# A graph-attention and expert layer on one core: the experts' first layer computed turned with its weights loaded per tile, ScalarE's order of copies and Gelus swapped, and the zeros of the sums stored during the sort

## The chip, the cores and the metric

The kernel runs on one core of a Trainium2 chip. Times are device microseconds (us) of one execution. The kernel before has a median of 1688.1 us over 3 runs (1687.31 to 1688.42). Engines are named TensorE (PE, its weight loads PEld), VectorE (DVE), ScalarE (ACT), GpSimd (POOL) and SyncE (SP, which here only issues transfers).

## The reference, cut to what matters

All inputs and outputs are float32. x is [3125, 256], with 50000 edges (src, dst) that carry 18 attributes each.

```python
h = layernorm(x)
x = x + gnn(h, edges)                 # 16 heads; softmax over the edges of a source node, sums per node
z = layernorm(x)                      # then, in the second half:
xn = layernorm(z) * gamma + beta
logits = xn @ Wr + br                 # 8 experts
top_vals, top_idx = top_k(logits, 2);  w = softmax(top_vals)
for e in range(8):
    h = gelu(xn @ W1[e] + b1[e])      # W1[e] is [256, 512], exact Gelu
    y += (h @ W2[e] + b2[e]) * w_full[..., e]    # W2[e] is [512, 256]; w_full is 0 for an expert not chosen
x = x + y
```

## The kernel before, in words

P is 128 rows, a block of nodes; there are NB = 25 blocks. One program per engine is written out by hand; engines meet through counting semaphores, and each engine, and SyncE's queue of transfers, works in program order. The stages follow each other:

1. **Start.** SyncE loads the indices, x, the projection's weights and the edge attributes, then fills the table of sorted edges with pads (41 stores of 360 KB, L432), loads all experts' W1 (L435, two transfers of 2 MB), then one small pad row of the attention weights (L439), stores zeros over the node sums (L443, 26 stores of 136 KB) and over the last rows of the query table (L444). Meanwhile VectorE and TensorE count the edges of each node (L711, L1444).
2. **Sort.** 49 batches of 1024 edges. For a batch VectorE works out each edge's place (L781 to L814), ScalarE and VectorE build its record, and GpSimd writes the records with 8 indirect transfers (L607). Woven into every second batch is one block of nodes: TensorE projects it (L1472), VectorE adds the bias (`projected`, L759 and L760), three bf16 parts are split off (`qkp`), and SyncE stores them to the key-value and query tables (L451 to L453) once `qkp3` is counted. `projected(t)` and ScalarE's `first_part(t)` wait for `kv_stored` to reach 48 t + 16, so that the stores of block t-1 have read their buffers; the 16 are those of the query table's zeros (L444). `after_sort` makes every engine wait for all scatters, all stores of the tables and all zeros (`cleared`).
3. **Attention**, 123 groups of 512 edges (about 630 to 1270 us). Its node sums are stored by SyncE. W2 is loaded in four parts along the way.
4. **Router**, 5 chunks of 5 blocks (to about 1397 us): sums are read back, x is updated and stored to the output, two experts are chosen per node, and GpSimd writes each node's row to the region of each of its experts (50 indirect transfers). b1 and b2 are loaded, each spread over all partitions.
5. **Experts.** NT = 57 tiles of 128 routed rows, with TR = 3 buffers of each kind; a tile belongs to one expert, whose number is read from `texp_i` into a register. The first 3 and last 3 tiles are written out, those between are a loop of 17 rounds of 3. For tile t: SyncE loads the rows `xt` (L533); TensorE turns them (`turn_tile`, 2 turns of 128x128); ScalarE copies them with gamma and beta (`copy_tile`, L1410); TensorE multiplies with W1 (`hidden`, L1689, 2 products of 512 columns, result [128 rows, 512]); VectorE adds b1 (`add_bias`, L1183); ScalarE takes Gelu (`gelu`, L1417); TensorE turns the result (`turn_hidden`, L1697, 4 turns) and VectorE copies it (`copy_hidden`, L1188); TensorE multiplies with W2 (`output`, L1705, 4 products of 256 columns); VectorE adds b2 and scales with the gate (L1194, L1197); GpSimd adds the tile to the output in memory (L669, an indirect transfer that accumulates, which waits for the stores of earlier tiles). A product in float32 is issued as two pairs of weight load and matmul, a turn as one.

TensorE's order in step t is `turn_hidden(t)`, `hidden(t+1)`, `turn_tile(t+2)`, `output(t)`; ScalarE's is `gelu(t+1)`, `copy_tile(t+2)`; VectorE's is `copy_hidden(t)`, `add_bias(t+1)`, `destine(t+2)`, `copy_results(t)`.

Of the kernel before, what the change touches and what calls it, by code (L numbers as in the profile page):

```python
# [5 lines left out]
P = 128  # L6
ALU = mybir.AluOpType
# [31 lines left out]
def gnn_ffn(nc, x, src, dst, edge_attr, Wqkv, bqkv, Wk_rpe, bk_rpe, Wq_rpe, bq_rpe,  # L39
# [13 lines left out]
    KD = DIM // P  # L53
# [78 lines left out]
    with ExitStack() as ctx:  # L132
# [5 lines left out]
        def sem(name):  # L138
# [13 lines left out]
        W1s = sb("W1s", [P, KD, NX * HID])  # L152
# [113 lines left out]
        b1s = sb("b1s", [P, NX * HID])  # L266
# [14 lines left out]
        dest = sb("dest", [P, NT], I32)  # L281

# [44 lines left out]
        hsum = [sb(f"hsum{n}", [P, HID]) for n in range(TR)]  # L327
        hid = [sb(f"hid{n}", [P, HID]) for n in range(TR)]
# [17 lines left out]
            zrows_ready sent0 xt_ready0 xt_ready1 xt_ready2 tx_done xt_copied more_ready gate_ready dest_ready h_done h_summed  # L346
            gelu_done th_done hT_copied y_done y_copied stored0 stored1 stored2 out_begun needs y_summed out_done
# [42 lines left out]
        def after_sort(engine):  # L390
# [5 lines left out]
            engine.wait_ge(S["kv_stored"], 48 * NB + 16)  # L396
            engine.wait_ge(S["cleared"], 16 * (NB + 1))
# [6 lines left out]
        def _(sp):  # L404
# [44 lines left out]
            with sp.Fori(0, NB - 1) as t:  # L449
# [3 lines left out]
                sp.dma_start(in_parts(q_dram[bass.ds(t * P, P), :]), qkp[:, :, 0:DH]).then_inc(S["kv_stored"], 16)  # L453
            sp.wait_ge(S["qkp3"], NB)
# [3 lines left out]

# [49 lines left out]
            sp.dma_start(b1s[:, :], b1.rearrange("e h -> (e h)").partition_broadcast(P)).then_inc(S["ex_w"], 16)  # L508
# [165 lines left out]
        def _(dve):  # L674
# [490 lines left out]
            dve.wait_ge(S["ex_w"], 16 * (KD + MH + 2))  # L1165
# [13 lines left out]
            def add_bias(t, k):  # L1179
                ex = expert_of(t)  # L1180
                dve.wait_ge(S["h_done"], t + 1)
                ge(dve, S["gelu_done"], t - TR + 1)
                V.tensor_tensor(hsum[k][:, :], bank[1 + k][:, :], b1s[:, bass.ds(ex * HID, HID)], ALU.add).then_inc(S["h_summed"], 1)  # L1183

            def copy_hidden(t, k):
                dve.wait_ge(S["th_done"], t + 1)
                ge(dve, S["y_done"], t - TR + 1)
                V.tensor_copy(hidT[k][:, :], bank[4][:, :]).then_inc(S["hT_copied"], 1)  # L1188

# [11 lines left out]
            add_bias(0, 0)  # L1201
# [546 lines left out]
```

## Time and profile before

| | |
|---|---|
| median of 3 runs | 1688.1 us (1687.31 to 1688.42) |
| profiled execution, its own time | 1685.55 us |
| its span | 1683.7 us |
| busy: PE, DVE, POOL, ACT | 1331.0, 1058.4, 1025.3, 682.1 us |
| start | 0 to about 88 us |
| sort | about 88 to 630 us |
| attention | about 630 to 1270 us |
| router | about 1270 to 1397 us |
| experts | 1398 us to the end |

The profile is of one execution. Its page has the busy time of each engine, then the span in 40 equal slices (of 42.1 us here) with a digit for the busy tenths, the granted clock of TensorE in tenths of full speed, and what the DMA engines moved. The chain of waits follows the work that ended last backwards from the end; a timeline lists an engine's instructions, merged where they follow each other, with the idle time ahead and what ended it.

### The profile page before, as it was taken

The numbers are of one execution on the slowest core, as the hardware profiler recorded it, in microseconds if no ns is written. First come the engines' busy times: TensorE is split into PE (matmuls) and PEld (weight loads), VectorE is DVE, ScalarE is ACT, GpSimd is POOL, SyncE is SP. The second block draws the span as 40 slices with busy tenths as digits, with TensorE's granted clock in tenths as the row PEclk, the third lists the DMA queues.
The fourth block names the chain that finished last, engine by engine and source line by source line (L and its number), as shares of the span: only waits on it lengthen the run. The fifth ranks groups of instructions, "written<-read, shape, count | busy, mean of one in ns | idle before, by whom it ended". The sixth has DMA issues, their size and how long they took to land.

```text
span 1683.7 us, 36706 instructions
## 1 busy us (share of the span) xinstructions
PE 1331.0 (79%) x8040; PEld 1015.8 (60%) x8041; DVE 1058.4 (63%) x3637; ACT 682.1 (41%) x2296; POOL 1025.3 (61%) x1032
## 2 busy tenths in 40 slices
PE   5838787877777756999999999999992436999996
PEld 5736666665666534677777777777771433666664
DVE  6566666666666654677687777777773652555553
ACT  4413222222222215566566666666650542222221
POOL 1057777777777777777777777777760472333332
PEclk9966655566666657999999999999996557999999
DMA  8931111111111117889988888888864432333332
GB/s 245 391 117 45 39 38 35 39 39 35 39 39 39 38 46 220 272 277 281 279 261 255 254 256 253 254 256 254 252 205 137 154 119 73 52 54 55 54 54 28
DMA packets 188961, 245.46 MB, mean 146 GB/s; under 512 B 66620, under 2 KB 155564, under 8 KB 188520
## 3 DMA queue, kind: packets, MB, share of 16 engines
q0 software_dynamic: 55024, 138.30, 29.6%
q1 hardware_dynamic: 133880, 106.60, 20.7%
q14 instruction: 45, 0.37, 0.1%
q8 instruction: 12, 0.20, 0.1%
HBM read 171.11 MB, written 74.72 MB: 146 GB/s over the span
## 4 chain that ended last, share of the span: by engine, by line
PE 36%; POOL 20%; issue 13%; DMA 13%; DVE 9%; SPq 5%; ACT 2%; DVEq 0%; POOLq 0%; ACTq 0%
POOL sorted_edges L607 12%; DMA kv<-kv_table,rec 7%; PE bank L1596 7%; POOL kv L622 7%; PE bank L1689 7%; PE bank L1705 6%; PE bank L1574 3%; PE bank L1571 3%; DMA sorted_edges<-recb,pos 3%; PE bank L1568 3%; SPq L432 3%; DVE same L801 2%; PE bank L1697 1%; PE bank L1555 1%; POOL routed_rows L652 1%
## 5 line engine op out<-in xcount | busy, mean ns | idle before, releaser
L622 POOL DMA_INDIRECT kv<-kv_table,rec x492 | 470.2, 956 | 155.6 <-issue 131.1
L607 POOL DMA_INDIRECT sorted_edges<-recb,pos x392 | 401.7, 1025 | 217.4 <-issue 115.6
L1596 PE MATMUL bank<-wv,ohw 128*128 128x272 f32 x984 | 249.6, 397 | 1.0 <-ACT sums L1338 1.0
L669 POOL DMA_INDIRECT out_x<-yt,dest x57 | 89.0, 1561 | 191.9 <-DVE yt L1197 137.5
L1596 PEld LDWEIGHTS bank<-wv,ohw 128*128 128x128 f32 x984 | 180.3, 193 | 34.1 <-issue 1.5
L948 DVE TENSOR_TENSOR wv<-kv,bank 128x1024 f32<-128x1024 f32 x123 | 148.8, 1210 | 0.3 <-ACT bank L1329 0.3
L1508 PEld LDWEIGHTS bank<-cnt,loBT 128*128 128x128 f32 x784 | 129.2, 258 | 9.8 <-issue 9.5
L1508 PE MATMUL bank<-cnt,loBT 128*128 128x25 f32 x784 | 133.2, 326 | 1.1 <-issue 0.9
L1568 PE MATMUL bank<-Wrpe,eaT 116*128 116x256 bf16 x492 | 97.1, 279 | 43.2 <-DMA kv<-kv_table,rec 36.9
L1689 PE MATMUL bank<-W1s,xtT 128*128 x228 | 115.7, 631 | 15.9 <-issue 9.1
L1571 PE MATMUL bank<-qw,ohT 128*128 128x256 bf16 x738 | 124.6, 278 | 0.0
L1574 PE MATMUL bank<-kv,identb 128*128 128x256 bf16 x738 | 124.4, 279 | 0.0
L1486 PE MATMUL bank<-hiA,loB 128*128 (+1 forms) x392 | 53.8, 243 | 87.9 <-DVE loB L711 87.7
L1338 ACT ACTIVATE sums<-bank 128x272 f32<-128x272 f32 x123 | 48.9, 397 | 164.5 <-PE bank L1596 112.9
L932 DVE TENSOR_TENSOR_SCAN fw<-pen,bank 16x128 f32<-16x128 f32 x123 | 50.1, 408 | 102.5 <-PE bank L1581 102.1
L1322 ACT ACTIVATE ke<-bank 128x256 f32<-128x256 f32 x246 | 80.9, 381 | 79.5 <-PE bank L1574 74.8
L1417 ACT ACTIVATE hid<-hsum 128x512 f32<-128x512 f32 x57 | 35.9, 630 | 190.3 <-DVE hsum L1183 190.3
L801 DVE SCALAR_TENSOR_TENSOR same<-bank,s_f,lower 128x128 bf16<-128x128 f32 x392 | 110.0, 346 | 0.0
L788 DVE TENSOR_TENSOR eres<-ea_raw,recb 128x144 f32<-128x144 bf16 (+1 forms) x49 | 15.1, 307 | 150.7 <-ACT recb L1262 150.7
L1705 PE MATMUL bank<-W2s,hidT 128*128 x456 | 108.0, 380 | 1.2 <-DVE hidT L1188 1.2
L1257 ACT ACTIVATE recb<-t_i 128x8 int32 (+1 forms) x49 | 10.6, 216 | 233.8 <-DMA sorted_edges<-recb,pos 233.8
L1486 PEld LDWEIGHTS bank<-hiA,loB 128*128 128x128 bf16 x392 | 48.7, 146 | 93.5 <-issue 80.2
(264 smaller groups left out, 2793.6 us busy)
## 6 DMA issues: line engine op xcount, KB each, us to landing
sorted_edges<-padrec SPq DMA_DIRECT2D x41, 360.0 KB
rec<-sorted_edges SPq DMA_DIRECT2D x123, 120.0 KB
node_sums<-sums SPq DMA_DIRECT2D x123, 119.0 KB
qw<-q_table SPq DMA_DIRECT2D x123, 96.0 KB
kv<-kv_table,rec POOLq DMA_INDIRECT x492
xt<-routed_rows SPq DMA_DIRECT2D x57, 130.0 KB, 2.1
sorted_edges<-recb,pos POOLq DMA_INDIRECT x392
W1s<-in_L_ffn_W SPq DMA_DIRECT2D x2, 2048.0 KB, 16.0
```

Source lines behind the costliest of these rows:

```text
L607: nc.gpsimd.indirect_dma_start(rec_dram, bass.IndirectOffsetOnAxis(pos[k][:, j:j + 1], 0), recb[k][:, j, :], None).then_inc(S[f"scat{k}"], 16)
L622: nc.gpsimd.indirect_dma_start(kv[k][:, j, :], None, kv_dram, bass.IndirectOffsetOnAxis(rec[k][:, j, F_T:F_T + 1].bitcast(I32), 0)).then_i ...
L801: V.scalar_tensor_tensor(same[:, j, :], bank[4 + j // 4][0:EP, (j % 4) * P:(j % 4) * P + EP], col, lower[0:EP, 0:EP], ALU.is_equal, ALU.mu ...
L948: V.tensor_tensor(wv[k % 2][:, :, :, 0:DV], kv[k][:, :, KW:KV].rearrange("p j (h d) -> p j h d", d=DV), weights(k).unsqueeze(3).to_broadca ...
L1486: T.matmul(bank[k][:, j * NB:(j + 1) * NB], loB[k][:, :, j], hiA[:, :, bass.ds(i * TB + j, 1)].rearrange("p n a -> p (n a)"), start=True, ...
L1508: mm = T.matmul(bank[6][0:EP, j * NB:(j + 1) * NB], loBT[k][:, j, 0:EP], cnt[k][:, j, :], start=True, stop=True, skip_group_check=True)
L1568: T.matmul(o[:, j, :], eaT[k % 2][:, (2 * n + j) * P:(2 * n + j + 1) * P], Wrpe[:, :], start=(j == 0), stop=False, skip_group_check=True)
L1571: T.matmul(o[:, :, 0:DH], ohT[k % 2][:, :], qw[k][:, a:a + 1, :].to_broadcast([P, 2, DH]), start=False, stop=False, skip_group_check=True)
L1574: mm = T.matmul(o[:, :, DH:2 * DH], identb[:, :], kv[k][:, pair, 0:KW].bitcast(BF16)[:, :, a * DH:(a + 1) * DH], start=False, stop=(a == P ...
L1596: mm = T.matmul(bank[2][:, 0:AW], oh32[k][:, :], wv[k % 2][:, j, :, :].rearrange("p h d -> p (h d)"), start=(j == 0), stop=(j == G - 1))
L1689: mm = T.matmul(bank[1 + k][:, :], xtT[k][:, a, :], W1s[:, a, bass.ds(ex * HID, HID)], start=(a == 0), stop=(a == KD - 1))
L1705: mm = T.matmul(bank[5 + k][:, 0:DIM], hidT[k][:, m * P:(m + 1) * P], W2s[:, m, bass.ds(ex * DIM, DIM)], start=(m == 0), stop=(m == MH - 1))
```

## The change

- **W1 per tile.** The array of all W1 and the array `b1s` go. Each tile has a buffer `W1t` (512 KB, three of them) that SyncE loads with the tile's expert right behind the tile's rows. b1 is loaded once as `b1T`, [128, 32], with one word per descriptor, in the place of the old W1 load.
- **The first layer is computed turned.** The weights are now what is loaded into the array, and the turned rows stream through: 8 products of 128 columns give hidden units on partitions and rows on columns. Nothing has to be turned ahead of the second layer: `turn_hidden`, `copy_hidden` and `add_bias` go. ScalarE takes Gelu straight from TensorE's result in four pieces with b1 as the bias of each, and reads the expert's number itself.
- **ScalarE's order** in step t is now `copy_tile(t+2)`, `gelu(t+1)`.
- **Zeros during the sort.** Node sums are zeroed block by block behind the stores of each block's rows; two more stores and the query table's zeros come at the end of the sort and count in `cleared`. The waits of `projected` and `first_part` become 48 t.

The diff, cut to its core (declarations of buffers and semaphores are left out):

```diff
@@ sync
-            for k in range(KD):
-                sp.dma_start(W1s[:, k, :].rearrange("p (e h) -> p e h", h=HID),
-                             W1[:, k * P:(k + 1) * P, :].rearrange("e p h -> p e h")).then_inc(S["ex_w"], 16)
+            sp.dma_start(b1T[:, :], b1.rearrange("e (m p) -> p (e m)", p=P), allow_slow_non_contiguous=True).then_inc(S["ex_w"], 16)
...
-            sp.wait_ge(S["zwide_ready"], 1)
-            for b in range(NB + 1):
-                sp.dma_start(sums_dram[b * P:(b + 1) * P, :], zwide[:, :]).then_inc(S["cleared"], 16)
-            sp.dma_start(q_dram[NODES:NODES + P, :], zwide[:, 0:KW]).then_inc(S["kv_stored"], 16)
...
+            def store_block(t):
                 sp.wait_ge(S["qkp3"], t + 1)
...
                 sp.dma_start(in_parts(q_dram[bass.ds(t * P, P), :]), qkp[:, :, 0:DH]).then_inc(S["kv_stored"], 16)
+                sp.dma_start(sums_dram[bass.ds(t * P, P), :], zwide[:, :]).then_inc(S["cleared"], 16)
...
+            for rows in (sums_dram[(NB - 1) * P:NODES, :], sums_dram[NODES:NODES + P, :]):
+                sp.dma_start(rows, zwide[:, :]).then_inc(S["cleared"], 16)
+            sp.dma_start(q_dram[NODES:NODES + P, :], zwide[:, 0:KW]).then_inc(S["cleared"], 16)
...
-            sp.dma_start(b1s[:, :], b1.rearrange("e h -> (e h)").partition_broadcast(P)).then_inc(S["ex_w"], 16)
...
             def load_tile(t, k, i):
+                first = sp.value_load(row_i[0:1, bass.ds(t, 1)], min_val=0, max_val=NULL)
+                ex = sp.value_load(texp_i[0:1, bass.ds(t, 1)], min_val=0, max_val=NX - 1)
                 ge(sp, S["tx_done"], t - TR + 1)
                 ge(sp, S["dest_ready"], t - TR + 1)
-                first = sp.value_load(row_i[0:1, bass.ds(t, 1)], min_val=0, max_val=NULL)
                 sp.dma_start(xt[k][:, :], routed_dram[bass.ds(first, P), :]).then_inc(S[f"xt_ready{k}"], 16)
+                ge(sp, S["h_done"], t - TR + 1)
+                sp.dma_start(W1t[k][:, :, :], W1[bass.ds(ex, 1), :, :].rearrange("e (a p) h -> p (e a) h", p=P))\
+                    .then_inc(S[f"w1_ready{k}"], 16)
@@ vector
-                ge(dve, S["kv_stored"], 48 * t + 16)
+                ge(dve, S["kv_stored"], 48 * t)
...
-                copy_hidden(t, k)
-                if inner or t + 1 < NT:
-                    add_bias(t + 1, (k + 1) % TR)
@@ scalar
             def gelu(t, k):
-                act.wait_ge(S["h_summed"], t + 1)
-                ge(act, S["th_done"], t - TR + 1)
-                A.activation(hid[k][:, :], hsum[k][:, :], ACT.Gelu).then_inc(S["gelu_done"], 1)
+                ex = act.value_load(texp_i[0:1, bass.ds(t, 1)], min_val=0, max_val=NX - 1)
+                act.wait_ge(S["h_done"], t + 1)
+                ge(act, S["y_done"], t - TR + 1)
+                for m in range(MH):
+                    ins = A.activation(hidT[k][:, m * P:(m + 1) * P], bank[1 + k][:, m * P:(m + 1) * P], ACT.Gelu,
+                                       bias=b1T[:, bass.ds(ex * MH + m, 1)])
+                ins.then_inc(S["gelu_done"], 1)
...
+                if inner or t + 2 < NT:
+                    copy_tile(t + 2, (k + 2) % TR)
                 if inner or t + 1 < NT:
                     gelu(t + 1, (k + 1) % TR)
-                if inner or t + 2 < NT:
-                    copy_tile(t + 2, (k + 2) % TR)
@@ tensor
-            def hidden(t, k):
-                ex = expert_of(t)
+            def hidden(t, k, i):
+                pe.wait_ge(S[f"w1_ready{k}"], 16 * i + 16)
                 pe.wait_ge(S["xt_copied"], t + 1)
-                ge(pe, S["h_summed"], t - TR + 1)
-                for a in range(KD):
-                    mm = T.matmul(bank[1 + k][:, :], xtT[k][:, a, :], W1s[:, a, bass.ds(ex * HID, HID)],
-                                  start=(a == 0), stop=(a == KD - 1))
+                ge(pe, S["gelu_done"], t - TR + 1)
+                for m in range(MH):
+                    for a in range(KD):
+                        mm = T.matmul(bank[1 + k][:, m * P:(m + 1) * P], W1t[k][:, a, m * P:(m + 1) * P], xtT[k][:, a, :],
+                                      start=(a == 0), stop=(a == KD - 1), skip_group_check=True)
                 mm.then_inc(S["h_done"], 1)
...
             def output(t, k):
                 ex = expert_of(t)
-                pe.wait_ge(S["hT_copied"], t + 1)
+                pe.wait_ge(S["gelu_done"], t + 1)
...
-                turn_hidden(t, k)
                 if inner or t + 1 < NT:
-                    hidden(t + 1, (k + 1) % TR)
+                    hidden(t + 1, (k + 1) % TR, i + (k + 1) // TR)
```

## Rows read from the trace of the kernel before

**Rows 1.** The page: span, TensorE's granted clock and GB/s in 40 slices.

```profile
span 1683.7 us, 36706 instructions
PEclk9966655566666657999999999999996557999999
GB/s 245 391 117 45 39 38 35 39 39 35 39 39 39 38 46 220 272 277 281 279 261 255 254 256 253 254 256 254 252 205 137 154 119 73 52 54 55 54 54 28
```

**Rows 2.** Timeline of SyncE's queue: start us, us, engine line op, count.

```profile
72.01 5.11 SPq L435 DMA_DIRECT2D W1s<-in_L_ffn_W  x2
125.93 0.35 SPq L451 DMA_DIRECT2D kv_table<-kvrow  x1
...
620.02 4.05 SPq L457 DMA_DIRECT2D q_table<-qkp  x1
```

**Rows 3.** Timeline of GpSimd and VectorE, 89 to 132 us; in brackets the idle time.

```profile
89.47 1.17 POOL L607 DMA_INDIRECT sorted_edges<-recb,pos  x1 [80.02 <-DVE pos L814]
...
103.14 0.42 DVE L759 TENSOR_TENSOR kvrow<-bank,bias 128x256 f32<-128x256 f32 x1 [12.97 <-DMA q_table<-zwide]
...
129.82 0.97 POOL L607 DMA_INDIRECT sorted_edges<-recb,pos  x1 [5.65 <-DVE pos L814]
...
131.33 0.42 DVE L759 TENSOR_TENSOR kvrow<-bank,bias 128x256 f32<-128x256 f32 x1 [0.22 <-DVE cnt L781]
```

**Rows 4.** The chain of waits in the experts: start us, us, what.

```profile
1409.50 2.93 PE bank L1689 x4
1414.81 1.93 PE bank L1689 x4
...
1666.00 1.98 PE bank L1689 x4
1671.41 2.00 PE bank L1705 x8
```

**Rows 5.** Timeline of TensorE's matmuls, one tile of the experts.

```profile
1503.44 1.98 PE L1689 MATMUL bank<-W1s,xtT 128*128 x4 [0.22 <-issue]
1505.25 0.38 PE L1678 MATMUL bank<-ident,xt 128*128 128x128 f32 x2
1505.47 1.89 PE L1705 MATMUL bank<-W2s,hidT 128*128 x8
1507.20 0.60 PE L1697 MATMUL bank<-ident,hid 128*128 128x128 f32 x4
1508.02 0.69 PE L1689 MATMUL bank<-W1s,xtT 128*128 x1 [0.21 <-issue]
```

**Rows 6.** Three stretches: length, busy PE PEld DVE ACT POOL, clock, DMA share, GB/s.

```profile
79.00:92.00 13.00, 11.13 (x102) 9.48 (x102) 8.55 (x43) 4.52 (x15) 2.15 (x2) 1.00 0.99 351
200.00:400.00 200.00, 156.84 (x960) 124.59 (x959) 126.06 (x609) 55.31 (x180) 152.69 (x151) 0.60 0.13 39
1416.00:1660.00 244.00, 228.55 (x944) 149.09 (x943) 126.41 (x367) 69.06 (x157) 82.75 (x53) 1.00 0.33 53
```

**Rows 7.** DMA issues: KB of each, median us from issue to landing.

```profile
W1s<-in_L_ffn_W SPq DMA_DIRECT2D x2, 2048.0 KB, 16.0
...
out_x<-yt,dest POOLq DMA_INDIRECT x57, 3.8
...
gamT<-in_L_ffn_gamma SPq DMA_DIRECT2D x1, 1.0 KB, 2.5
```

**Rows 8.** The chain of waits at the end of the sort.

```profile
620.02 6.74 DMA q_table<-qkp
...
627.57 2.18 DMA sorted_edges<-recb,pos
```

**Rows 9.** Timeline of TensorE's weight loads, from 84 and from 1313 us.

```profile
84.00 1.86 PEld L1508 LDWEIGHTS bank<-cnt,loBT 128*128 128x128 f32 x16 [0.40 <-issue]
...
1312.95 4.34 PEld L1651 LDWEIGHTS bank<-Wr_s,xnT 128*128 128x128 f32 x20 [2.64 <-ACT xnT L1387]
```

**Rows 10.** Groups of instructions, 1420 to 1660 us: busy us, mean ns of one.

```profile
L1410 ACT ACTIVATE xtT<-bank,betT,gamT 128x128 f32<-128x128 f32 x102 | 40.3, 445 | 0.0
```

More of the change, by code:

```diff
@@ L151, in gnn_ffn @@
         Wrpe = sb("Wrpe", [STK, 2 * DH], BF16)
-        W1s = sb("W1s", [P, KD, NX * HID])
+        b1T = sb("b1T", [P, NX * MH])
         rstd = sb("rstd", [P, NB])
@@ L265, in gnn_ffn @@
         br_s = sb("br_s", [P, NX])
-        b1s = sb("b1s", [P, NX * HID])
         b2s = sb("b2s", [P, NX * DIM])
@@ L281, in gnn_ffn @@
         dest = sb("dest", [P, NT], I32)
+        W1t = [sb(f"W1t{n}", [P, KD, HID]) for n in range(TR)]
         routing = ExitStack()
@@ L326, in gnn_ffn @@
         xtT = [sb(f"xtT{n}", [P, KD, P]) for n in range(TR)]
-        hsum = [sb(f"hsum{n}", [P, HID]) for n in range(TR)]
-        hid = [sb(f"hid{n}", [P, HID]) for n in range(TR)]
         hidT = [sb(f"hidT{n}", [P, HID]) for n in range(TR)]
@@ L345, in gnn_ffn @@
             norm_ready hnT_done xnT_ready logit_done router hit_ready counted slots slot_ready route gate_exp filled
-            zrows_ready sent0 xt_ready0 xt_ready1 xt_ready2 tx_done xt_copied more_ready gate_ready dest_ready h_done h_summed
-            gelu_done th_done hT_copied y_done y_copied stored0 stored1 stored2 out_begun needs y_summed out_done
+            zrows_ready sent0 xt_ready0 xt_ready1 xt_ready2 w1_ready0 w1_ready1 w1_ready2 tx_done xt_copied more_ready gate_ready dest_ready h_done
+            gelu_done y_done y_copied stored0 stored1 stored2 out_begun needs y_summed out_done
             acc_in0 acc_in1 acc_in2 acc_in3 acc_in4 rows_begun""".split()
@@ L395, in after_sort @@
             engine.wait_ge(S["scat1"], 16 * TB * (NBATCH - EVENS))
-            engine.wait_ge(S["kv_stored"], 48 * NB + 16)
-            engine.wait_ge(S["cleared"], 16 * (NB + 1))
+            engine.wait_ge(S["kv_stored"], 48 * NB)
+            engine.wait_ge(S["cleared"], 16 * (NB + 2))
             engine.wait_ge(S["wstk"], 2 * PARTS + 5)
@@ L453, in _ @@
                 sp.dma_start(in_parts(q_dram[bass.ds(t * P, P), :]), qkp[:, :, 0:DH]).then_inc(S["kv_stored"], 16)
+                sp.dma_start(sums_dram[bass.ds(t * P, P), :], zwide[:, :]).then_inc(S["cleared"], 16)
+            sp.wait_ge(S["zwide_ready"], 1)
+            with sp.Fori(0, NB - 1) as t:
+                store_block(t)
             sp.wait_ge(S["qkp3"], NB)
@@ L1164, in _ @@
             V.tensor_scalar(needs_i[:, 1:NT], needs[:, 1:NT], 16.0, None, ALU.mult).then_inc(S["needs"], 1)
-            dve.wait_ge(S["ex_w"], 16 * (KD + MH + 2))
+            dve.wait_ge(S["ex_w"], 16 * (MH + 2))
             def destine(t, k, i):
@@ L1242, in first_part @@
                 act.wait_ge(S["table_ready"], t + 1)
-                ge(act, S["kv_stored"], 48 * t + 16)
+                ge(act, S["kv_stored"], 48 * t)
                 A.activation(qkp[:, 0, :], qk32[:, :], ACT.Copy).then_inc(S["qkp1"], 1)
@@ L1668, in _ @@
             count_hits(NCH - 1)
-            pe.wait_ge(S["ex_w"], 16 * (KD + MH + 2))
+            pe.wait_ge(S["ex_w"], 16 * (MH + 2))
             pe.wait_ge(S["route"], ROUTE)
@@ L1682, in expert_of @@
                 return pe.value_load(texp_i[0:1, bass.ds(t, 1)], min_val=0, max_val=NX - 1)
-            def hidden(t, k):
-                ex = expert_of(t)
+            def hidden(t, k, i):
+                pe.wait_ge(S[f"w1_ready{k}"], 16 * i + 16)
                 pe.wait_ge(S["xt_copied"], t + 1)
-                ge(pe, S["h_summed"], t - TR + 1)
-                for a in range(KD):
-                    mm = T.matmul(bank[1 + k][:, :], xtT[k][:, a, :], W1s[:, a, bass.ds(ex * HID, HID)],
-                                  start=(a == 0), stop=(a == KD - 1))
-                mm.then_inc(S["h_done"], 1)
-            def turn_hidden(t, k):
-                pe.wait_ge(S["gelu_done"], t + 1)
-                ge(pe, S["hT_copied"], t)
-                for m in range(MH):
-                    mm = T.transpose(bank[4][:, m * P:(m + 1) * P], hid[k][:, m * P:(m + 1) * P], ident[:, :])
-                mm.then_inc(S["th_done"], 1)
+                ge(pe, S["gelu_done"], t - TR + 1)
[3 more added lines that the diff above has]
+                                      start=(a == 0), stop=(a == KD - 1), skip_group_check=True)
+                mm.then_inc(S["h_done"], 1)
             def output(t, k):
                 ex = expert_of(t)
-                pe.wait_ge(S["hT_copied"], t + 1)
+                pe.wait_ge(S["gelu_done"], t + 1)
                 ge(pe, S["y_summed"], t - TR + 1)
@@ L1710, in _ @@
             turn_tile(1, 1, 0)
-            hidden(0, 0)
+            hidden(0, 0, 0)
             def multiply(t, k, i):
                 inner = not isinstance(t, int)
-                turn_hidden(t, k)
                 if inner or t + 1 < NT:
-                    hidden(t + 1, (k + 1) % TR)
+                    hidden(t + 1, (k + 1) % TR, i + (k + 1) // TR)
                 if inner or t + 2 < NT:
```

12 lines of the change are left out of this document (2 added, 10 removed).

## The prediction

> **What bounds the kernel now.** I read the page first: which engine is busy in which slice, then the chain of waits by stage, then timelines where the diff touches the code. [rows 1] shows a span of 1683.7 us whose slices differ: the start (to about 84 us) moves 245 to 391 GB/s, the sort that follows 35 to 46, and the last seven slices (experts, 57 tiles) again have TensorE at full clock and only 28 to 73 GB/s. The diff touches the start, the sort and the experts; attention (about 630 to 1270 us) and the router are untouched.
>
> Start: SyncE's queue issues in order the pads, W1s, Wrpe's pad row, 26 stores of zeros and q_table's zeros [rows 2]. VectorE has nothing to do from 90.17 us until 103.14: 12.97 us, released by q_table's zeros [rows 3]. The cause is in the code: `projected(0)` waits for kv_stored >= 16, which only that store gives.
>
> Experts: the chain has the first layer's matmuls of one tile after another. From 1414.81 to 1666.00 there are 54 steps, so 251.2/54 = 4.65 us a tile [rows 4]. One tile in the timeline [rows 5]: first layer 1503.44 to 1505.25 (1.81), two turns of x to 1505.47 (0.22), second layer to 1507.20 (1.73), four turns of the hidden tile, with a gap, to the next first layer at 1508.02 (0.82). Sum 4.58. TensorE sets the pace; no other engine and no transfer ends last.
>
> **The change, part by part.**
>
> *Start and sort: -13.0 us.* Tile t = 0 now waits for no store (48 * 0 is skipped), so the 12.97 us go. What is late next? The spell has one releaser, the zeros, so the matmuls of block 0 were done; and the pads are in memory, since GpSimd scatters from 89.47 on, before the zeros have landed. GpSimd's third batch starts at 129.82 after a wait for VectorE [rows 3], so it moves with VectorE, and everything in the sort's loop waits on work of the loop itself: in 200 to 400 us GpSimd is busy for 152.7 of 200 and the DMA share is 0.13 [rows 6]. The shift therefore lasts to the sort's end.
> What is added there:
> (a) b1T, one transfer of 4096 single words, issued at 72 us in the place of W1s [rows 2]. Bounds from gamT, 256 words, 2.5 us to landing [rows 7]: nothing more than that, or 16 times it, 40 us, landing at 112. The first store of kv rows is issued at 125.93 now [rows 2], 113 after; it has to land before VectorE takes block 1's results, at 131.33 now [rows 3], 118.4 after. So even 40 us costs nothing or 1 to 2 us. I take 0.
> The Trainium skill, page "DMA: Bandwidth & Descriptors", section "Rules for kernel authors", speaks against this load: a last dimension that isn't contiguous becomes one descriptor per element. No row here shows the 4096; by that rule it would be 4096 descriptors, still inside the 41 us before the first store.
> (b) One store of zeros (136 KB) per block, at 391 GB/s [rows 1] some 0.35 us of the queue's 21 us per block; it is issued behind the three that are waited for, and nobody waits for it before the sort ends. 0.
> (c) At the end, three stores come behind q_table's last, which lands at 626.76. GpSimd's last scatter lands at 629.75 and ends last [rows 8]. Three issues of about 0.5 us, after q_table's, whose issue ends at 624.07 [rows 2], plus the same 2.7 us to landing give 628.3. Hidden by 1.4 us; if landing is slower, up to 1 us. I take 0.
> W1s (4 MB) and b1s (2 MB) leave the two busiest stretches of DMA, but no step of the chain there waits on them: 0.
>
> *Experts, one tile.* Removed from TensorE: four turns and the gap, 0.82. First layer: before, two products of 512 columns (four instructions, 1.81); after, eight products of 128 columns, each as two passes: 16 pairs of weight load and matmul. The price of a pair is read in two places [rows 9]. At full clock (1.00 from 79 to 92 us [rows 6]) 16 loads with matmuls of only 25 columns take 1.86: 0.116 each with the last one's run-out, 1.86/16, or about 0.111 from start to start. At half clock (slice 32 [rows 1]) 20 loads with 8 columns take 4.34: 0.217 each, twice as much. The pass over 128 columns costs half of what the second layer's 256 cost, 1.73/8/2 = 0.108. Load and pass are equally long. Do they overlap? In the turns they do: two in 0.22 = 0.11 each, load included [rows 5]. So 16 x 0.111 = 1.78. Upper bound, load and pass in series: 16 x 0.219 = 3.50. I take 1.78, as the turns show overlap and no row shows a series.
> Tile after: 1.78 + 0.22 + 1.73 = 3.73. The loop's average is 0.07 above the tile shown (4.65 against 4.58); I keep 0.05: 3.78. Steps: 54 x (4.65 - 3.78) = -47.
>
> Does anything else now set the pace? With first layer starting at T:
> - ScalarE: x turned at T+2.3; two copies take 40.3/51 = 0.79 (one alone 0.445, so 0.345 apart [rows 10]) to T+3.1; four Gelus with a bias: 0.445 + 3 x 0.345 = 1.5, plus the read of the expert's number, to about T+4.9. The second layer of that tile comes at T+3.78+2.0 = T+5.8. 0.9 us spare. The next first layer wants x at T+3.78, has it at T+3.1. With the old order of ScalarE (Gelu first) x would come at T+4.3: this is what the reordering avoids.
> - VectorE only loses work (bias sum, copy): no bound.
> - GpSimd: a store waits for the one two tiles earlier; landing 3.8 us after its issue [rows 7], so it needs 2 x pace above 3.8 and some register work. Held while the landing stays under 7.
> - W1 loads, 512 KB each: at 391 GB/s [rows 1] 1.34 us of all engines. xt and the stores take a share of 0.33 now [rows 6], 0.33 x 4.65 = 1.53 us a tile. Together 2.87 of 3.78, 76%. The load of tile t is issued when the first layer of t-3 is done and is wanted 3 x 3.78 - 1.9 = 9.4 us later. Bounds of its latency: 2.5 us (the smallest load) and 16.0 (W1s, 2 MB each, two behind full pads) [rows 7]; a quarter of the bytes on free queues: I take 3.5. Hidden.
>
> *Head and tail.* Tile 0: the first xt waits for one more register read, and xt(1) comes behind W1(0), which costs up to half a us. The wait for Gelu and the four turns, all at half clock, that stand ahead of the second first layer (1409.50 now [rows 4]) go, about 2 us; and TensorE, with no pause there, may get its full clock earlier. -3 (bounds -1 and -5). Tail: last first layer 1666.00 to last second layer 1671.41 [rows 4], 5.4 us; after: 2.0 to its end, 1.9 for four Gelus, 4.0. -1.4.
>
> **Sum.** -13.0 - 47 - 3 - 1.4 = -64.4. The profiled execution took 1685.55 us (span 1683.7); that gives 1621.2. The median of the runs is 2.55 above it: 1688.1 - 64.4 = 1623.7. Forecast 1624.
>
> **Rivals.**
> 1. *The register read becomes visible.* TensorE reads the expert's number ahead of each output. Before the first layer such a read leaves a gap now: four turns need 0.44, the next starts after 0.82, so 0.38 [rows 5]. If it moves ahead of the second layer: pace 4.16, 54 x 0.38 = 20.5 back: 1644. Against it: now the second layer, with its own read, follows the turns of x at once (1505.25 + 0.22 = 1505.47), as long matmuls stand before it; after, 16 short pairs stand there, 1.78 us, still more than the read.
> 2. *Slower: loads of weights do not overlap passes over 128 columns.* Place: the first layer. Price 16 x 0.219 = 3.50, pace 5.50, 54 x 0.85 = +46; less 13 and 1.4: 1720. It decides from pace 4.97 on (54 x 0.32 = 17.4, the rest of the gain), a pair of 0.185. Against it: the turns at 0.11.
> The Trainium skill, page "TensorE: Matmul & The Clock Gate", Part 3, "What overlaps and what doesn't", says that a weight load overlaps matmuls in flight only where the row groups differ; here they are the same. By that rule this rival is the forecast. The turns [rows 5] contradict it: same rows, 0.11 a pair.
> 3. *The small words hold the start.* If b1T takes over 47 us the stores of block 0 wait behind it and the 13 us are lost in part: up to 1637. For it: gamT's 2.5 us for 256. Against: that is mostly the latency of one transfer.
>
> **How the numbers follow.** Forecast (pace up to 3.95): 0.65, own range 1613 to 1634. Rival 1 and like delays of 0.2 to 0.7 a tile (slow Gelus, landing of stores): 0.18, 1634 to 1660. Rival 3: 0.07, 1630 to 1640. Rival 2, or W1 late: 0.07, above 1692. No change: 0.02. 1% is left for a gain below 1613. Low: 3.6 a tile and a head of -5: 1612. High 1655 leaves out rival 2 and the end of rival 1, about 0.12. 0.2% (3.4 us) is what a measurement of this kernel can tell from no change. Faster 0.91, same 0.02, slower 0.07.
>
> **What would show it.** VectorE's idle spell before kvrow gone and the last scatter at about 617 instead of 630; first layers 3.78 apart; 16 weight loads of it in about 1.85; no gap ahead of the second layer; TensorE's clock at full from the third tile; xt and W1 never the releaser of a matmul after tile 1. Wrong: pairs of 0.15 or more, ScalarE or a DMA as releaser inside the loop, or the sort shifted by less than 12.

## The result

The changed kernel takes 1624.3 us (median of 4 runs, 1619.4 to 1627.6), the kernel before on the same chip 1688.3 (1687.3 to 1690.4). The ratio is 0.962, 95% interval 0.9604 to 0.9636: 64.0 us less, where 64.4 were forecast. The profiled execution took 1621.57 us with a span of 1619.8; the sum made against the profiled execution of before had given 1621.2.

The page of the changed kernel: the span, then granted clock of TensorE, DMA share and GB/s in 40 slices, to be held against [rows 1].

```profile
span 1619.8 us, 37840 instructions
...
PEclk9976566756565655999999999999999655799999
DMA  8901111111111116889988888888886423688884
GB/s 243 331 27 47 47 46 40 40 47 45 47 46 47 46 47 173 264 273 273 278 265 261 254 256 253 254 252 254 257 251 189 152 98 111 188 211 207 211 210 104
```

The last seven slices moved 28 to 73 GB/s before and now move up to 211: W1 is loaded there, tile by tile.

**Start and sort.** The timeline of VectorE and GpSimd in the changed kernel, 89 to 119 us; in brackets the idle time ahead of a row and what ended it.

```profile
89.47 1.18 POOL L610 DMA_INDIRECT sorted_edges<-recb,pos  x1 [80.02 <-DVE pos L817]
...
90.56 0.42 DVE L762 TENSOR_TENSOR kvrow<-bank,bias 128x256 f32<-128x256 f32 x1 [0.37 <-PE bank L1467]
...
117.04 0.97 POOL L610 DMA_INDIRECT sorted_edges<-recb,pos  x1 [1.43 <-DVE pos L817]
```

Of the 12.97 us of [rows 3] 0.37 is left, and its releaser is no longer a store but TensorE. GpSimd's third batch has moved from 129.82 to 117.04 with VectorE. The end of the sort, in the chain of waits (start us, us, what), which answers to [rows 8]:

```profile
612.16 2.13 DMA q_table<-zwide
...
615.88 2.23 DMA sorted_edges<-recb,pos
```

The zeros for q_table, the last of the moved stores, land at 614.29, and GpSimd's last scatter is issued and lands after them, at 618.11, 3.8 us later. So the three stores are hidden. The scatter starts 11.69 us earlier than in [rows 8].

**Experts.** The timeline of one tile in the changed kernel, TensorE and ScalarE, against [rows 5]:

```profile
1435.92 1.95 PE L1686 MATMUL bank<-xtT,W1t 128*128 128x128 f32 x16
...
1437.70 0.38 PE L1673 MATMUL bank<-ident,xt 128*128 128x128 f32 x2
...
1437.92 1.89 PE L1695 MATMUL bank<-W2s,hidT 128*128 x8
...
1438.12 0.81 ACT L1398 ACTIVATE xtT<-bank,betT,gamT 128x128 f32<-128x128 f32 x2 [1.71 <-PE bank L1673]
...
1438.91 1.14 ACT L1407 ACTIVATE hidT<-bank,b1T 128x128 f32<-128x128 f32 x4
...
1439.65 1.95 PE L1686 MATMUL bank<-xtT,W1t 128*128 128x128 f32 x16
```

From start to start: 1.78 for the 16 pairs, 0.22 for the turns of x, 1.73 for the second layer, 3.73 in all. No row of TensorE has a bracket: it is never idle. A row's own duration (1.95) counts the run-out of its last matmul, so the differences of the starts are what adds up. Over the loop, in the chain of waits (against [rows 4]):

```profile
1402.50 1.78 PE bank L1686 x16
...
1604.01 1.78 PE bank L1686 x16
1605.79 3.47 PE bank L1695 x16
```

54 steps in 201.51 us are 3.732 a tile, where [rows 4] have 4.652. The same stretch in a window (length, then busy us of PE, PEld, DVE, ACT, POOL, then clock, DMA share, GB/s; against the third of [rows 6]) and the landings in it (KB each, median us; against [rows 7]):

```profile
1402.00:1600.00 198.00, 198.00 (x1381) 187.04 (x1380) 62.39 (x265) 102.41 (x318) 82.76 (x53) 1.00 0.83 207
...
W1t<-in_L_ffn_W SPq DMA_DIRECT2D x52, 512.0 KB, 4.1
xt<-routed_rows SPq DMA_DIRECT2D x52, 130.0 KB, 3.1
out_x<-yt,dest POOLq DMA_INDIRECT x53, 5.1
```

TensorE is busy for all of the 198 us, and its weight loads for 187 of them beside the passes: loads and passes overlap.

**Head.** The timeline around the first tiles of the experts in the changed kernel:

```profile
1383.36 0.97 POOL L655 DMA_INDIRECT routed_rows<-hn,slot  x1 [0.30 <-issue]
1387.25 0.36 SPq L533 DMA_DIRECT2D xt<-routed_rows  x1
1387.82 0.41 SPq L535 DMA_DIRECT2D W1t<-in_L_ffn_W  x1
...
1389.88 0.34 SPq L533 DMA_DIRECT2D xt<-routed_rows  x1
...
1393.79 0.69 PE L1673 MATMUL bank<-ident,xt 128*128 128x128 f32 x2 [3.67 <-DMA xt<-routed_rows]
...
1394.27 5.33 PE L1686 MATMUL bank<-xtT,W1t 128*128 128x128 f32 x32
```

The first layer of tile 0 stands behind the turn of tile 1 in TensorE's order, and tile 1's rows are asked for at 1389.88, behind W1(0) and tile 1's two register reads, and are there at 1393.7. The first layer of tile 0 starts 10.9 us after the start of the last routed scatter (1383.36). In the kernel before that distance was 8.2.

The four stretches of the span add up. Last sort scatter: 11.7 earlier. From the last routed scatter to the third first layer 0.8 less (19.1 against 20.0). Steps 54 x (4.652 - 3.732) = 49.7. From the last first layer to the start of the last second layer's eight matmuls, before 5.4; now the last first layer is followed by 16 matmuls of two tiles at 1605.79, the last eight from about 1607.5, so 3.5: 1.9 less. Together 64.1, and attention and the router, which the diff leaves alone, took 0.2 us more than before (767.5 against 767.3 us from the last sort scatter to the last routed one). That leaves the 63.9 by which the spans differ. The same stretch took between 765.2 and 770.0 us in the thirteen traces of this study (e7, with its smaller rings, is the longest), so that these two agree so closely is chance.

### The profile page after: what moved, and what is told of

Read it like the earlier page. It is cut to its first block, busy times and chain, and to the rows that moved or that the text cites. A ratio compares the mean times of both kernels' runs of the same rounds, so it can differ in the third digit from the quotient of the medians.

```text
span 1619.8 us, 37840 instructions
## 1 busy us (share of the span) xinstructions
PE 1294.6 (80%) x8496; PEld 1055.6 (65%) x8497; DVE 988.4 (61%) x3523; ACT 716.6 (44%) x2468; POOL 1027.1 (63%) x1032
## 4 chain that ended last, share of the span: by engine, by line
PE 34%; POOL 24%; issue 14%; DMA 12%; DVE 10%; ACT 3%; SPq 1%; DVEq 0%; POOLq 0%; ACTq 0%
POOL sorted_edges L610 12%; POOL kv L625 11%; DMA kv<-kv_table,rec 7%; PE bank L1686 6%; PE bank L1695 6%; PE bank L1591 5%; PE bank L1439 3%; DMA sorted_edges<-recb,pos 3%; PE bank L1569 3%; PE bank L1566 3%; DVE same L804 3%; PE bank L1563 2%; POOL routed_rows L655 1%; DVE loB L714 1%; ACT recb L1250 1%
## 5 line engine op out<-in xcount | busy, mean ns | idle before, releaser
L1245 ACT ACTIVATE recb<-t_i 128x8 int32 (+1 forms) x49 | 10.6, 216 | 243.0 <-DMA sorted_edges<-recb,pos 243.0
L1686 PEld LDWEIGHTS bank<-xtT,W1t 128*128 128x128 f32 x912 | 112.2, 194 | 2.8
L1686 PE MATMUL bank<-xtT,W1t 128*128 128x128 f32 x912 | 112.4, 277 | 0.0
L1186 DVE TENSOR_TENSOR ysum<-bank,b2s 128x256 f32<-128x256 f32 x57 | 24.2, 425 | 143.3 <-PE bank L1695 143.3
```

The costliest lines, as they stand in the source:

```text
L1686: mm = T.matmul(bank[1 + k][:, m * P:(m + 1) * P], W1t[k][:, a, m * P:(m + 1) * P], xtT[k][:, a, :], start=(a == 0), stop=(a == KD - 1), s ...
```

## The experiments

Each is compared with the kernel before on its own chip (medians 1685.3, 1684.0 and 1685.8 in the three groups below).

### The two halves

Only the half in the sort: the stores of zeros and their waits as in the change, the experts as before. The other has the experts of the change, and the zeros ahead of the sort as before.

```diff
e1, on the kernel before:
-            for b in range(NB + 1):
-                sp.dma_start(sums_dram[b * P:(b + 1) * P, :], zwide[:, :]).then_inc(S["cleared"], 16)
-            sp.dma_start(q_dram[NODES:NODES + P, :], zwide[:, 0:KW]).then_inc(S["kv_stored"], 16)
...
+                sp.dma_start(sums_dram[bass.ds(t * P, P), :], zwide[:, :]).then_inc(S["cleared"], 16)
...
-                ge(dve, S["kv_stored"], 48 * t + 16)
+                ge(dve, S["kv_stored"], 48 * t)
e2, on the changed kernel: the same lines turned back
```

Expected of the first: 

> The kernel before with the sort part alone: zeros per block, waits of 48 t; W1, b1 and the experts as before. Theory: VectorE's spell before kvrow goes as in the changed kernel, the last scatter starts at about 616, the rest is untouched: -11.5 us, 1676.5. Rival (the 4 MB of W1 in front of the pad row are part of what held the start, so the waits alone give less): -8 or less, 1680.

Measured 1672.8 us (1671.7 to 1673.9), ratio 0.9924 (0.9906 to 0.9942): 12.4 less. The theory stands; the rival's 8 or less falls.

Expected of the second: 

> The changed kernel with the sort part undone: 26 stores of zeros ahead of the sort, query zeros counted in kv_stored, waits of 48 t + 16. Theory: the experts give -52; and with the 4 MB of W1 gone from the queue the zeros land earlier, at about 95 to 96 instead of 103, so another -7: 1629. The two parts then overlap: alone they sum to more than the 64 of both. Rival (parts add up): the zeros still land at 103, -52, 1636.

Measured 1627.5 us (1625.4 to 1631.0), ratio 0.9661 (0.9639 to 0.9683): 57.8 less. The halves sum to 70.2, more than the 64 of the whole, and the timeline of VectorE in e2 shows why:

```profile
97.08 0.42 DVE L761 TENSOR_TENSOR kvrow<-bank,bias 128x256 f32<-128x256 f32 x1 [6.35 <-DMA q_table<-zwide]
```

The wait for the zeros is still there, but 6.35 us and not 12.97: the 4 MB of W1s ahead of them in the queue are gone. VectorE starts block 0 at 103.14 with neither half, at 97.08 with the experts' half alone, at 90.22 with the sort's half alone and at 90.56 with both. So 6 us of the start come with either half and are counted twice in the sum of the two, as expected. The forecast put all 13 us on the wait, which holds for the whole and would have been wrong for the second half alone.

### Which part of the tile gave what

W1 is loaded per tile as in the change, but the product stays as before (x as weights, 512 columns, bias on VectorE, four turns of the hidden tile, zeros early); some rings of the attention stage are cut to fit.

```diff
e7:  the kernel before with
-    mm = T.matmul(bank[1 + k][:, :], xtT[k][:, a, :], W1s[:, a, bass.ds(ex * HID, HID)], ...)
+    mm = T.matmul(bank[1 + k][:, :], xtT[k][:, a, :], W1t[k][:, a, :], ...)
```

> The kernel before with W1 loaded per tile into three buffers, in the old form of the product (512 columns, turns kept, b1 added by VectorE); no register read ahead of the first layer, as its address is fixed now. Start: with W1 gone from the queue the zeros land 7 to 10 us earlier. Theory A (the gap of 0.38 before the first layer is the register read and address work): pace 4.65 - 0.2 or more = 4.4, -12; in all 1688 - 12 - 8 + 2 (head) = 1670. Theory B (the gap is the wait for ScalarE's copy of x): pace 4.65, 1682.

Measured 1657.8 us (1656.3 to 1661.4), ratio 0.9843 (0.9822 to 0.9865): 27.4 less, where theory A had 18 and theory B 6. The timeline of TensorE:

```profile
1472.89 0.60 PE L1698 MATMUL bank<-ident,hid 128*128 128x128 f32 x4
1473.37 1.98 PE L1690 MATMUL bank<-W1t,xtT 128*128 128x512 f32 x4
...
1477.14 0.60 PE L1698 MATMUL bank<-ident,hid 128*128 128x128 f32 x4
1477.68 1.98 PE L1690 MATMUL bank<-W1t,xtT 128*128 128x512 f32 x4
```

In [rows 5] the first layer starts 0.82 us after the four turns; here it is 0.48 and 0.54, and the turns themselves take 0.44. So nearly all of the gap of 0.38 was the read of the expert's number and the address worked out from it, which a product on a fixed buffer doesn't need. The window from 1410 to 1610 us holds 186 of these matmuls, 46.5 tiles, so 4.30 us each. That is 19 us for 54 steps, where theory A had 12; and VectorE starts block 0 at 91.47, 11.7 us earlier and not 8. Of the 0.92 us that the change gains a tile, 0.35 are this gap and 0.57 the turned product without the four turns. Loading W1 per tile costs the loop nothing: here too no matmul of the window waits for W1.

### ScalarE's order

```diff
e3:  the changed kernel with
-    copy_tile(t + 2, ...); gelu(t + 1, ...)
+    gelu(t + 1, ...); copy_tile(t + 2, ...)
```

> The changed kernel with ScalarE's old order, gelu(t+1) ahead of copy_tile(t+2). Theory: Gelus start at T+2.05 and take 1.14, the copies end at T+4.0, the next first layer waits for them: pace 4.05 instead of 3.73, 54 x 0.32 = +17, 1641, with ScalarE's xtT as the releaser of the first layer. Rival (order makes no difference as ScalarE has 1.8 us idle a tile): 1624.

Measured 1644.2 us (1641.7 to 1646.7), ratio 0.9758 (0.9737 to 0.9779), some 23 us more than the 0.962 of the change (17 were expected). The waits of the loop (us in total, times, longest) and two first layers of e3:

```profile
PEld bank L1686 <- ACT xtT L1398: 16.6, 32, 0.6
```

```profile
1471.84 2.05 PE L1686 MATMUL bank<-xtT,W1t 128*128 128x128 f32 x16 [0.25 <-ACT xtT L1398]
...
1474.10 1.14 ACT L1407 ACTIVATE hidT<-bank,b1T 128x128 f32<-128x128 f32 x4 [2.39 <-PE bank L1686]
1475.11 0.82 ACT L1398 ACTIVATE xtT<-bank,betT,gamT 128x128 f32<-128x128 f32 x2
...
1475.98 2.05 PE L1686 MATMUL bank<-xtT,W1t 128*128 128x128 f32 x16 [0.15 <-ACT xtT L1398]
```

The first layer at 1475.98 waits for copies that end at 1475.93, and these stood behind the Gelus: 4.1 us a tile in place of 3.73. So the new order of ScalarE is worth some 0.4 us a tile; the forecast had x at T+4.3 for this order, and it came at T+4.1.

### The moved stores, and W1 ahead

Four kernels on one chip: the changed kernel again; with all zeros stored ahead of the sort, the wait dropped all the same (e4); with the W1 of tiles 0 to 2 loaded as soon as the experts are known, and left out of `load_tile` for these tiles (e5); with both (e6).

```diff
e4:
+    for b in range(NB + 1):
+        sp.dma_start(sums_dram[b * P:(b + 1) * P, :], zwide[:, :]).then_inc(S["cleared"], 16)
+    sp.dma_start(q_dram[NODES:NODES + P, :], zwide[:, 0:KW]).then_inc(S["cleared"], 16)
     (ahead of the loop; the stores of zeros within and behind it are gone)
e5:
+    for t in range(TR):
+        ex = sp.value_load(texp_i[0:1, t:t + 1], ...)
+        sp.dma_start(W1t[t][:, :, :], W1[bass.ds(ex, 1), :, :] ...)
     sp.wait_ge(S["filled"], 16 * (NX + 1))
```

Expected of the changed kernel again: 

> The changed kernel itself, beside the next three on one chip: 1620 to 1628.

Expected of e4: 

> The changed kernel with all zeros stored ahead of the sort as before, counted in cleared, the waits staying 48 t. Theory (the gain of the sort part is all in the wait that went; the stores of zeros in the loop cost 0.05 us per block): the last scatter starts 1 us earlier than 615.88, 1 us less than the changed kernel. Rival (the move of the stores matters, as the early ones delay the pads or the first scatters): the sort starts later, +5 or more.

Expected of e5: 

> The changed kernel with the W1 of tiles 0 to 2 loaded as soon as the tiles' experts are known, ahead of the wait for the routed rows, and no read of the expert's number by SyncE for those tiles. Theory (the head lost 2.9 us because xt(1) stands behind W1(0) and two register reads): first layer 5.7 us after the last routed row lands instead of 8.6, -3. Rival (the first layer waits for something else in the head): 0.

Expected of e6: 

> Both of the two edits before: -4 against the changed kernel, 1620.

Measured 1619.6 (1617.9 to 1622.9), 1620.0 (1618.1 to 1621.0), 1619.6 (1618.1 to 1623.2) and 1618.8 us (1617.8 to 1622.7), ratios 0.9622, 0.9621, 0.9621 and 0.9621, each within 0.0013. None differs from another by what can be measured. For e4 that says that the start's gain is the wait, not the place of the stores: its last sort scatter starts at 614.48, that of the repeated changed kernel at 614.55.

For e5, and with it for e6, it is a miss: 3 and 4 us less were expected. The timeline of e5's head:

```profile
1380.17 0.97 POOL L663 DMA_INDIRECT routed_rows<-hn,slot  x1 [0.31 <-issue]
1381.27 3.22 SPq L527 DMA_DIRECT2D W1t<-in_L_ffn_W  x3
1385.33 4.59 SPq L539 DMA_DIRECT2D xt<-routed_rows  x4
...
1388.57 0.66 PE L1681 MATMUL bank<-ident,xt 128*128 128x128 f32 x2 [26.22 <-DMA xt<-routed_rows]
...
1390.30 0.66 PE L1681 MATMUL bank<-ident,xt 128*128 128x128 f32 x2 [1.07 <-ACT xtT L1406]
...
1390.75 5.55 PE L1694 MATMUL bank<-xtT,W1t 128*128 128x128 f32 x32
```

Here tile 1 is no longer late (its turn waits only for ScalarE's copy of tile 0), but tile 0 is: the three reads and loads put in front hold SyncE's queue to 1384.5, xt(0) is issued at 1385.33 and turned 8.4 us after the last scatter's start, 6.2 in the repeated changed kernel. Of these 2.2 us 1.3 are the later issue (5.2 against 3.9 us after the scatter) and 0.9 the time from issue to turn (3.2 against 2.3). The two cancel: first layer 10.6 us after it, against 10.8.

### Twice the loads, one more read, another order at the head

Expected of the changed kernel with each tile's W1 loaded twice:

```diff
e8:
+    sp.dma_start(W1d[k][:, :, :], W1[bass.ds(ex, 1), :, :] ...).then_inc(S[f"w1_ready{k}"], 16)
-    pe.wait_ge(S[f"w1_ready{k}"], 16 * i + 16)
+    pe.wait_ge(S[f"w1_ready{k}"], 32 * i + 32)
```

> The changed kernel with each expert tile's W1 loaded twice (second copy into buffers that nobody reads; the first layer waits for both). Theory (shares of the DMA view are real room, the experts now stand close to it): in the experts the DMA share was 0.33 at 4.65 us a tile without W1 loads and 0.83 at 3.73 us with one, so one W1 load takes 0.83 x 3.73 - 0.33 x 4.65 = 1.57 us of all engines; with two a tile needs 3.10 + 1.57 = 4.67 us of them, more than the 3.73 of TensorE. The pace becomes 4.7 or a little more, W1 the releaser of the first layer, and the time 1619.6 + 54 x 0.94 = 1671. Rival (a share counts queues that only wait for one another, there is more room than it says): the pace stays at 3.73, the share does not go up by much, time 1620.

Measured 1648.8 us (1646.0 to 1650.6), ratio 0.9779 (0.9762 to 0.9796). The window over its loop, who waited in it (us in total, times, longest), and two pieces of the chain that ended last:

```profile
1402.00:1600.00 198.00, 188.29 (x1281) 172.09 (x1280) 55.15 (x233) 95.94 (x297) 70.27 (x45) 1.00 1.00 318
```

```profile
DVE yt L1192 <- DMA out_x<-yt,dest: 92.2, 32, 6.0
...
PE bank L1689 <- DMA W1t<-in_L_ffn_W: 7.5, 9, 1.8
...
SPq L24 <- DVE gate L1180: 37.3, 18, 5.0
```

```profile
1593.10 6.45 DMA out_x<-yt,dest
...
1600.40 6.37 DMA out_x<-yt,dest
```

The time lies between the two theories. The share does go to 1.00 and W1 does release first layers, but only nine times; the first layer of the third tile starts at 1404.16 and the last at 1624.41, 4.08 us a tile and not 4.67.

What set this pace is neither theory's limit but GpSimd's chain of stores. From 1422 us to the end the chain that ended last holds the stores to out_x and nothing of TensorE. A store waits for the one two tiles earlier, and where the expert changes for the one just before. From 1428.93 to 1600.40 23 such links follow each other, 7.5 us each: the landing, now 6.4 us by the median and 5.1 in the changed kernel, and about 1 us until the next store starts. 42 tiles go by in them, 4.08 us each. So VectorE waits 92.2 us, in 32 spells, for stores to land before it can fill `yt` again; behind it `gate` comes late, and SyncE waits 37.3 us, in 18 spells, before it asks for the next rows and then for their W1. Neither wait stands in the changed kernel's window. The first layers that wait longest for W1 (at 1443.26, 1464.10, 1492.39, 1585.85 and 1607.72) are those whose W1 was asked for only 5.5 to 6.1 us before, after a wait of SyncE for `gate` of 3.8 to 5.0 us. The fuller DMA queues thus reach the first layer by way of the stores. Whether two loads of W1 alone would fit into 3.73 us is not shown.

By the shares, the second load added 4.08 x 1.00 - 3.73 x 0.83 = 0.98 us of all engines, where the first seemed to take 1.57. In bytes the changed kernel moves 207 GB/s, 65% of the 318 that the same queues move here. So the share of 0.83 overstates how near the experts stand to the limit. That a transfer's time counts in full also where it only shares its way with others would explain it, but is argued and not shown. Of the 29 us by which e8 is above the changed kernel's 1619.6 of the group before (a group on another chip, where the kernel before was 1.8 us faster), 54 x 0.35 = 19 are pace. At the end GpSimd has stores in arrears: its last is issued at 1638.92, 14.5 us after the start of the last first layer, in the repeated changed kernel at 1608.31, 7.4 after it; that is some 7 us more. The rest, 3 to 4 us, lies ahead of the experts (last routed scatter at 1384.75 against 1380.49). Of it 2.6 us stand already at the end of the sort (last scatter at 617.17 against 614.55): TensorE's projection of block 0 took 3.72 us and not 1.94 and the 16 matmuls ahead of it 3.58 and not 2.21, so that VectorE starts block 0 at 92.58 and not 90.26. The other 1.6 us lie in attention and the router, whose length varies by more than that.

```diff
e9:  (in hidden, ahead of its waits)
+    expert_of(t)
```

> The changed kernel with TensorE's sequencer reading the expert's number once more, ahead of the first layer (the value is not used). Theory (in the kernel before, the first layer came 0.38 us late because its sequencer read and worked out an address behind four short turns of 0.44 us; now 1.73 us of the second layer of the tile before stand ahead, and the sequencer is that far ahead of the matmuls): pace 3.73 as without it, time 1620. Rival (a read stands in the open wherever it is put, and the changed kernel gains by having one read fewer): 0.38 a tile more, 54 x 0.38 = 20.5, time 1640.

Measured 1621.7 us (1619.5 to 1623.8), ratio 0.9625 (0.9609 to 0.9642). First layers of e9:

```profile
1471.13 1.95 PE L1687 MATMUL bank<-xtT,W1t 128*128 128x128 f32 x16
...
1474.86 1.95 PE L1687 MATMUL bank<-xtT,W1t 128*128 128x128 f32 x16
```

Steps of 3.73. One more read ahead of the first layer is free, behind 1.73 us of second layer; behind 0.44 us of turns the read with its address showed as 0.38. The value is not used for an address here, so e9 leaves open what the address alone would cost in that place.

```diff
e10: SyncE, ahead of the tiles' loop
+    heads = [(value_load of row 0 / 1, value_load of expert 0 / 1)]    (ahead of the wait for the routed rows)
+    xt(0), xt(1), W1(0), W1(1)       (after it, in this order; load_tile leaves tiles 0 and 1 out)
```

> The changed kernel with SyncE's loads of the first two tiles in another order: their four register reads ahead of the wait for the routed rows, then xt(0), xt(1), W1(0), W1(1), in place of xt(0), W1(0), xt(1), W1(1) with the reads between them. Theory (the first layer of tile 0 stands behind the turn of tile 1 in TensorE's order, so it waits for xt(1), which is issued 2.6 us after xt(0) and lands 3.85 us later beside W1(0)): xt(1) is in memory 2 to 3 us earlier, the first layer starts 8.4 us after the start of the last routed scatter and not 10.8, and the experts end some 2 us earlier: 1617.5. Rival (W1(0) would then be the one that ends last): first layer at 10 us or more after it, time 1619.5.

Measured 1619.7 us (1617.3 to 1620.1), ratio 0.961 (0.9594 to 0.9626); e9, which runs at the changed kernel's pace, was 2.1 us longer on the same chip. The timeline of its head:

```profile
1381.77 0.96 POOL L664 DMA_INDIRECT routed_rows<-hn,slot  x1 [0.30 <-issue]
1384.85 1.11 SPq L530 DMA_DIRECT2D xt<-routed_rows  x2
1386.15 0.95 SPq L532 DMA_DIRECT2D W1t<-in_L_ffn_W  x2
...
1389.78 6.35 PE L1695 MATMUL bank<-xtT,W1t 128*128 128x128 f32 x32 [0.33 <-DMA W1t<-in_L_ffn_W]
...
1398.08 1.95 PE L1695 MATMUL bank<-xtT,W1t 128*128 128x128 f32 x16
```

The first layer starts 8.0 us after the start of the last routed scatter (expected 8.4), and the third 16.3 after it, 19.0 in the repeated changed kernel (1399.45 after 1380.49). That is 2.6 us by the traces; of the times, the 2.1 us lie inside the spread of the runs, so the trace shows the gain and the times on the whole do not settle it. It is the fastest kernel of the study by its ratio, by no more than the intervals allow.

## Why the prediction was right, and where it was not

**Start and sort, 13.0 forecast, 11.7 measured.** The mechanism stands: the wait went, and e1 gives 12.4 us alone. The forecast named a shift under 12 as a sign against it, and in the changed kernel's profile it is under 12. The mis-sized term is the answer to "What is late next?", taken as nothing. TensorE was next, and VectorE waited 0.37 us for it, since the projection of block 0 took longer in this execution. The timeline of TensorE at 86.82 us:

```profile
86.82 3.63 PE L1467 MATMUL bank<-Wqkv_s,xlT 128*128 128x512 f32 x4
```

The kernel before has 1.94 for the same four, at the same time; the granted clock from 79 to 92 us was 0.87 here and 1.00 in [rows 6]. In the repeated changed kernel the clock was 1.00, the four took 1.94 again, and the shift was 13.0 us (last scatter at 614.55). That cost 0.2 us at GpSimd's third batch, which moved by 12.8 (129.82 to 117.04). The other 1.1 us went inside the sort's loop, for which these runs show no cause; its end varies by 3.3 us (613.9 to 617.2) among the kernels without the wait. The three late stores were hidden as said, by 3.8 us from landing to landing where 1.4 was forecast.

**b1T: 0, measured 0, and rival 3 falls.** The first store of kv rows was issued at 113.14 us, as forecast. What b1T really costs its queue can be read by holding e2 against e7, which differ at this place only in it: the zeros behind it release VectorE at 97.08 with it and at 91.47 without, 5.6 us for 4096 words. It is far under the 40 of the upper bound and under the 47 that the rival needed. The Trainium skill, page "DMA: Bandwidth & Descriptors", section "Rules for kernel authors", warns of such a load (one descriptor per element); the traces agree, with 4716 packets under 512 bytes from 72 to 100 us in e2, which has b1T, and 609 in e7, which has not. The price was 5.6 us for 16 KB, and in the changed kernel nobody waits behind it.

**The tile, 3.73 by the sum, 3.73 measured.** Each of its three terms came out: 1.78, 0.22, 1.73. The step that failed is the 0.05 added for the loop's average over the tile shown: that excess lay in the idle time ahead of the first layer, behind the four turns, which varies from tile to tile (15.4 us in 52 spells from 1420 to 1660 us; 17 of them, 6.7 us, ended with ScalarE's copy of x). It went with the turns: in the changed kernel's window no first layer waits. With 3.732 the term is 49.7 and not 47. Rival 1, the read that becomes visible before the second layer: no gap in the tile shown, and e9 puts in one more read for nothing. Rival 2, a load that doesn't overlap its pass, would have needed pairs of 0.185 us or more; they take 0.111. The Trainium skill, page "TensorE: Matmul & The Clock Gate", Part 3, "What overlaps and what doesn't", lets a load overlap matmuls in flight only with other row groups; by that rule the time would be 1720. The trace does not agree: 16 pairs in 1.78 us, 187 us of loads inside 198 us of passes, all on the same rows. The same Part also names a background weight buffer for which a load is pulled ahead of matmuls in flight, and the trace is in keeping with that.

**What else could set the pace.** ScalarE as forecast, with more room: four Gelus take 1.14 and not 1.5, since the 0.345 between two copies of x was taken for them and they follow each other by about 0.26. The DMA share was forecast at 0.76 and is 0.83; in the sum 1.34 for W1 at 391 GB/s was too little, 1.57 by the shares. e8 shows that neither number is the room that is left. Landings: W1 4.1 (3.5 forecast, and 3.5 in the repeated changed kernel), stores 5.1 and below the 7 up to which the forecast had them hidden (3.8 before, xt 3.1 and 2.1 before). e8 shows that bound to be a little high: at a median of 6.4, with single ones up to 8, the stores set the pace. After tile 1 no matmul of the loop waits for xt or W1, as said.

**Head, 3 forecast, 0.8 measured.** The step that failed is "xt(1) comes behind W1(0), which costs up to half a us". It costs 2.7: xt(1) is asked for 2.6 us after xt(0), behind W1(0)'s issue and two register reads (each is two instructions of SyncE's queue), and lands 3.9 us later beside W1(0). I had counted the read added ahead of the first load, but not the time that W1(0)'s issue and the reads take between the first two. e10 takes this away and gets 2.6 us back, which with the 0.8 makes 3.4 against the 3 forecast. The other step held, and by more: from the first to the third first layer 8.2 us against 11.8, as the wait for Gelu and the turns are gone.

**Tail, 1.4 forecast, 1.9 measured.** The Gelus again, 1.14 for 1.5, and the second layers of the last two tiles follow each other at once.

The four errors (1.3 and 2.2 too much, 2.7 and 0.5 too little) leave 0.3 us, to which the stretches in between add little: that the total came within 0.4 us is luck, in the signs of the errors and in attention and the router, which could have differed by several us. What the working can claim is the tile, and the wait at the start.

## What to carry to other kernels

Turn a product round where its result is turned afterwards anyway: 16 short pairs cost 1.78 us where 4 long matmuls cost 1.81, and the four turns, a copy and a bias sum go. Before any such step, count the pace from start to start in one tile of the timeline, add the new pieces, and then ask each other engine at what time within the tile it delivers; the order of ScalarE's two steps alone decided some 23 us here. Where a loop gets a new load per tile, the first two rounds need their own order: rows of both tiles first, weights after, register reads ahead of the wait (e10, by its trace). And where stores are chained, as those of out_x, compare their landing with the time of the tiles between them before adding any load: two tiles of 3.73 us take 7.5, and of these about 1 goes to the steps between two stores (e8).

## What the runs showed of the hardware that was not expected

- The busy share of the DMA queues says little of the room that is left: 0.83 at 207 GB/s and 1.00 at 318 GB/s, with transfers of the same kinds. By the shares a second W1 load a tile took 0.98 us of all engines where the first had seemed to take 1.57.
- Landings lengthen long before that: the indirect store of out_x takes 3.8 us at 53 GB/s [rows 7], 5.1 at 207, 6.4 at 318; at 6.4 the chain of stores took the pace over from TensorE.
- A load of 4096 single words is issued in 0.44 us and holds what stands behind it in its queue for 5.6 us.
- Four Gelus over 128 columns with a bias of its own for each row take 1.14 us, less than four times the 0.345 at which two copies follow each other.
- One and the same projection, four matmuls at 86.82 us in both kernels, took 1.94 us in one execution and 3.63 in another, at a granted clock of 1.00 and 0.87 around it (79 to 92 us). In e8 it took 3.72 with 1.00 in the same window, so the window's clock alone does not tell it.
